# Edge attention over a graph: one stage of the edge loop moved one body later, score transposes moved to another PSUM bank

## The chip, the cores and the metric

One core of one Trainium2 chip runs the whole program. The metric is the device time of one launch in microseconds (us). "Group" below is 512 edges; the edge loop runs over 391 of them.

## The reference

A graph layer on 6250 nodes of 128 features and 200,000 edges of 128 features, with 8 heads of 16 numbers. Cut to what matters here:

```python
ke, ve = layer_norm(x_edge @ Wke), layer_norm(x_edge @ Wve)
rel_k  = layer_norm(concat([ke, k[:, src]]) @ relk_W + relk_b)
qk     = sum(q[:, dst] * rel_k, -1) / 4.0                  # a score per edge and head
lse    = log(segment_sum(exp(qk - m[dst]), dst)) + m       # m: segment_max
rel_v  = layer_norm(concat([ve, v[:, src]]) @ relv_W + relv_b)
h      = (qk - lse[:, dst])[..., None] * rel_v
agg    = segment_sum(h, dst)
z      = layer_norm(relu(agg @ z_W + z_b))
x      = layernorm(x + z)
```

The kernel splits the sum over h in two: the sum of rel_v and the sum of qk * rel_v per node, so that lse can be applied after the edges are done.

## The kernel before, in words

The program has three parts. `start` projects the nodes and codes the edges' targets, `edges` (line 932) is the loop over edges, `tail` makes the log-sum-exp of the scores and the node outputs. The change is in `edges` alone.

Each engine of `edges` runs its own list of bodies, written by `body(c, i, loop)` and ordered by semaphores alone. `every` (line 980) gives 24 bodies written out, a loop of 12 bodies per turn, and the remaining bodies written out. A body c does step s of group c - s for every step s, so a body is a software pipeline slice: different steps of different groups, one after the other. Per group the steps are these.

- SyncE (body from line 1016) loads the edge features `ea` (L1022), the rank features and the gather columns once in three groups (L1038, L1039), four windows of queries `qw` (L1048), and stores the sums `agg` of group c - 12 (L1053) and, once in three groups (a batch), the transposed scores `qkt` (L1058). POOL gathers node rows (L1257).
- TensorE: codes a 0/1 matrix into the bank `misc` (L1100), transposes the edge features into the bank `eat_ps` (L1107), makes the first half of the segment sums of group c - 9 (`sums`, L1078, bank `agg_ps`), the first projection y of group c - 1 (L1085), the second 0/1 matrix into `misc` (L1125), the queries' expansion qx (L1132), the second half of the sums, the second projection u of group c - 3 (L1085), and at the end of each third body the transposes of a batch's scores into `misc` (L1151).
- ScalarE copies and squares what TensorE and VectorE leave, and makes the inverse roots by Ln and Exp. The copies of the sums are L1163, the roots of group c - 7 L1221, L1230 and L1231. The copy of the transposed scores, L1238, is the last of its body, as L1151 is on TensorE. The first write of `misc` in the next body (L1100) waits for it (L1099).
- VectorE has nine instructions per body, in this order: L1275 adds the gathered rows (group c - 5), L1283 makes a part of the score (c - 8), L1292 the products with the queries (c - 6), L1301 the score, written into the last column of `hh` (c - 8), L1310 the sums over a head (c - 6), L1318 the second weight (c - 8), L1327 scales the projection u into `p` (c - 4), L1335 the weighted products `hh` (c - 8), L1345 the sums of squares (c - 2). L1283, L1301, L1318 and L1335 of one group are called the h set below.

Rings: `z` has 3 slots, `zs`, `zr` and `zw` 2, `p`, `hh` and `oh` 6, `agg` 4. The waits that guard a reuse count back by the ring's length, as in L1287 to L1291.

Of the kernel before, what the change touches and what calls it, by code (L numbers as in the profile page):

```python
# [5 lines left out]
P = 128  # L6
N, E, F, H, D = 6250, 200000, 128, 8, 16
C = D - 1
# [923 lines left out]
def edges(nc, a, t):  # L932
# [4 lines left out]
    sb, sem = ph.sb, ph.sem  # L937
    EA, QR, RR, PR, HR, OR, AG, ZR = 4, 6, 3, 6, 6, 6, 4, 3
    ea = sb("e_ea", [P, EA, TILES, F])
# [10 lines left out]
    z = sb("e_z", [P, ZR, TILES, 3 * H, D])  # L950
    zs = sb("e_zs", [P, 2, TILES, 3 * H])
    zln = sb("e_zln", [P, TILES, 2 * H])
    zr = sb("e_zr", [P, 2, TILES, H])
    zw = sb("e_zw", [P, 2, TILES, H, 2])
    qk0 = sb("e_qk0", [P, TILES, H])
# [54 lines left out]
    with nc.Block(no_gpsimd_drain=True) as block:  # L1010
# [55 lines left out]
        def _(pe):  # L1066
# [22 lines left out]
            def body(c, i, loop):  # L1089
                x = c - 4  # L1090
                if is_group(x, loop):
                    n, kb = UNROLL * i + x, (x // BATCH) % FB
                    pe.wait_ge(s_ft[kb], 32 * (i + (x // BATCH) // FB + 1))
                    if loop or x >= 2:
                        pe.wait_ge(s_oh, n - 1)
                    elif x == 1:
                        pe.wait_ge(s_oht, 1)
                    if loop or x >= 6 + BATCH - 1:
                        pe.wait_ge(s_qktc, batch(x - 6 - (BATCH - 1), i) + 1)  # L1099
                    nc.tensor.matmul(misc, t["nfeat"][:], feat[:, kb, (x % BATCH) * GE:(x % BATCH + 1) * GE], start=True, stop=True).then_inc(s_ohtp, 1)  # L1100
                if is_group(c, loop):
                    n, k = UNROLL * i + c, c % EA
                    pe.wait_ge(s_ea[k], 16 * use(c, i, EA) if loop or c < GROUPS - 1 else 16 * use(c, i, EA) + 16)
                    if loop or c >= 1:
                        pe.wait_ge(s_eat, n)
                    for j in range(TILES):
                        last = nc.tensor.transpose(eat_ps[:, j * P:(j + 1) * P], ea[:, k, j, :], ident[:])  # L1107
                    last.then_inc(s_tr, 1)
                sums(c - 9, i, loop, 0)
                x = c - 1  # L1110
                if is_group(x, loop):
                    n = UNROLL * i + x
                    pe.wait_ge(s_eat, n + 1)
                    if loop or x >= 1:
                        pe.wait_ge(s_ysq, n)
                    project(x, i, 0, y_ps, s_y)
                x = c - 5
                if is_group(x, loop):
                    n, k, kb = UNROLL * i + x, x % QR, (x // BATCH) % FB
                    pe.wait_ge(s_oht, n + 2 if loop or x < GROUPS - 1 else n + 1)  # L1120
                    if not loop and x == GROUPS - 1:
                        pe.wait_ge(s_qktc, (x - 5 - (BATCH - 1)) // BATCH + 1)
                    for j in range(TILES):
# [10 lines left out]
                    last.then_inc(s_qx, 1)  # L1134
                sums(c - 9, i, loop, 1)
                x = c - 3
                if is_group(x, loop):
# [3 lines left out]
                    project(x, i, 2 * HC, u_ps, s_u)  # L1141
                x = c - 9
                if is_batch_end(x, loop):
                    n, ng = UNROLL * i + x, groups_in(x, loop)
                    x0 = x - (ng - 1)
                    pe.wait_ge(s_oh, n + 5 if loop or x + 5 <= GROUPS else GROUPS)
                    if loop or x >= BATCH:
                        pe.wait_ge(s_qktc, batch(x, i))
                    h0 = x0 % HR
                    src = hh[:, h0:h0 + ng, :, :, 1, C].rearrange("p g t h -> p (g t h)")  # L1150
                    nc.tensor.transpose(misc[0:H * TILES * ng, 0:P], src, ident[:]).then_inc(s_qkt, 1)  # L1151
            every(pe, body, GROUPS + 9)

        @block.scalar
        def _(act):
# [9 lines left out]
            def body(c, i, loop):  # L1165
# [7 lines left out]
                if is_group(c, loop):  # L1173
# [4 lines left out]
                    nc.scalar.activation(eat[:, c % 4, :], eat_ps, ACT.Copy).then_inc(s_eat, 1)  # L1178
                copy_sums(c - 9, i, loop, 0)
                x = c - 5  # L1180
# [21 lines left out]
                if is_group(x, loop):  # L1202
                    n = UNROLL * i + x
                    act.wait_ge(s_ohp, n + 1)
                    if loop or x >= OR:
                        act.wait_ge(s_agg, 2 * (n - OR) + 2)
                    nc.scalar.activation(oh[:, x % OR, :, :].rearrange("p j n -> p (j n)"), misc, ACT.Relu).then_inc(s_oh, 1)  # L1207
                x = c - 3
                if is_group(x, loop):
# [6 lines left out]
                if is_group(x, loop):  # L1216
                    n = UNROLL * i + x
                    act.wait_ge(s_z, n + 1)
                    if loop or x >= 1:
                        act.wait_ge(s_zw, n)  # L1220
                    nc.scalar.activation(zln[:], zs[:, x % 2, :, 0:2 * H], ACT.Ln, bias=t["eps_c"][:, 0:1], scale=1.0 / D).then_inc(s_zl, 1)  # L1221
                copy_sums(c - 9, i, loop, 1)
                x = c - 7
                if is_group(x, loop):
                    n = UNROLL * i + x
                    act.wait_ge(s_zl, n + 1)
                    if loop or x >= 2:
                        act.wait_ge(s_qk0, n - 1)
                        act.wait_ge(s_h, n - 1)
                    nc.scalar.activation(zr[:, x % 2, :, :], zln[:, :, 0:2 * H:2], ACT.Exp, scale=-0.5).then_inc(s_zr, 1)  # L1230
                    nc.scalar.activation(zw[:, x % 2, :, :, 0], zln[:, :, 1:2 * H:2], ACT.Exp, scale=-0.5).then_inc(s_zw, 1)  # L1231
                x = c - 9
                if is_batch_end(x, loop):
                    b, kb, ng = batch(x, i), (x // BATCH) % 2, groups_in(x, loop)
                    act.wait_ge(s_qkt, b + 1)
                    if loop or x // BATCH >= 2:
                        act.wait_ge(s_qst[kb], 16 * (2 * i + (x // BATCH) // 2))
                    nc.scalar.activation(qkt[0:H * TILES * ng, kb, :], misc[0:H * TILES * ng, 0:P], ACT.Copy).then_inc(s_qktc, 1)  # L1238
            every(act, body, GROUPS + 9)

# [22 lines left out]
        def _(dve):  # L1263
# [5 lines left out]
            def body(c, i, loop):  # L1269
                x = c - 5  # L1270
                if is_group(x, loop):
# [4 lines left out]
                                    in1=rows[:, x % RR, :, :].rearrange("p t (h c) -> p (t h) c", c=C), op=ALU.add).then_inc(s_pt, 1)  # L1276
                x = c - 8
                if is_group(x, loop):
                    n = UNROLL * i + x
                    dve.wait_ge(s_zr, n + 1)  # L1280
                    if loop or x >= 1:
                        dve.wait_ge(s_qk, n)
                    v.tensor_tensor(out=qk0[:], in0=zs[:, x % 2, :, 2 * H:3 * H], in1=zr[:, x % 2, :, 0:H], op=ALU.mult).then_inc(s_qk0, 1)  # L1283
                x = c - 6
                if is_group(x, loop):
# [3 lines left out]
                    if loop or x >= ZR:  # L1289
# [3 lines left out]
                                    in1=qx_ps.rearrange("p (t h d) -> p t h d", t=TILES, d=D), op=ALU.mult).then_inc(s_pq, 1)  # L1293
                x = c - 8
                if is_group(x, loop):
# [7 lines left out]
                if is_group(x, loop):  # L1303
                    n = UNROLL * i + x
                    dve.wait_ge(s_psq, n + 1)
                    dve.wait_ge(s_pq, n + 1)
                    if loop or x >= 2:
                        dve.wait_ge(s_zl, n - 1)
                        dve.wait_ge(s_qk0, n - 1)
                    v.tensor_reduce(out=zs[:, x % 2, :, :], in_=z[:, x % ZR, :, :, 0:C], axis=AX.X, op=ALU.add).then_inc(s_z, 1)  # L1310
                x = c - 8
                if is_group(x, loop):
                    n = UNROLL * i + x
                    dve.wait_ge(s_qk, n + 1)
                    dve.wait_ge(s_zw, n + 1)
                    if loop or x >= 2:
                        dve.wait_ge(s_h, n - 1)
                    v.tensor_tensor(out=zw[:, x % 2, :, :, 1], in0=hh[:, x % HR, :, :, 1, C], in1=zw[:, x % 2, :, :, 0], op=ALU.mult).then_inc(s_w2, 1)  # L1318
                x = c - 4
                if is_group(x, loop):  # L1320
# [3 lines left out]
                    if loop or x >= PR:  # L1324
# [5 lines left out]
                                    op=ALU.mult).then_inc(s_p, 1)  # L1330
                x = c - 8
                if is_group(x, loop):
# [3 lines left out]
                                    in0=p[:, k, :, :, 1, 0:C].rearrange("p t h c -> p (t h) c").unsqueeze(2).to_broadcast([P, TILES * H, 2, C]),  # L1336
                                    in1=zw[:, x % 2, :, :, :].rearrange("p t h s -> p (t h) s").unsqueeze(3).to_broadcast([P, TILES * H, 2, C]),
                                    op=ALU.mult).then_inc(s_h, 1)
                x = c - 2
                if is_group(x, loop):  # L1340
# [4 lines left out]
                    v.tensor_reduce(out=yvar[:, x % 2, :, :], in_=ysq[:, x % 2, :, :].rearrange("p t (h c) -> p t h c", c=C), axis=AX.X, op=ALU.add).then_inc(s_yv, 1)  # L1345
            every(dve, body, GROUPS + 8)
    ph.close([])
# [739 lines left out]
```

## Time and profile before

| | us |
|---|---|
| Median of 3 runs | 3217.0 (3214.11 to 3222.64) |
| The profiled execution, whole | 3220.81 |
| Its span, first to last instruction | 3219.0 |
| VectorE busy | 3006.4 (93%) |
| TensorE matmul busy | 2882.8 (90%) |
| GpSimd busy | 2472.0 (77%) |
| ScalarE busy | 2333.3 (72%) |

The mean granted TensorE clock is 0.962 of full speed. The page is of one execution. A record runs from an instruction's start to its last write, so records of one engine can overlap; the distance from start to start tells an engine's pace.

### The profile page before, as it was taken

To read this page: it belongs to the slowest core of one execution; us is meant where nothing else is said; L and a number is where in the kernel's file an instruction comes from. 1 tells how busy PE (TensorE), PEld (TensorE's weight loads), DVE (VectorE), ACT (ScalarE), POOL (GpSimd) and SP (SyncE) were. 2 spreads that over 40 slices of the span, in tenths; PEclk is the share of its full clock that TensorE was granted. 3 is DMA by queue.
4 is the path that set the end of the run, shared out by engine and by line. 5 is a ranking of instruction groups with operands and counts; after the bars stand their busy time and mean duration, and the time that the engine had idled before them with its cause. 6 is when DMAs were issued, how large, how long until landed. Compare 5 with 4: busy or idle time off the path is not lost. (4 is left out here: it accounts for less than half of the span.)

```text
span 3219.0 us, 74828 instructions
## 1 busy us (share of the span) xinstructions
PE 2882.8 (90%) x18674; PEld 2511.5 (78%) x18870; DVE 3006.4 (93%) x4142; ACT 2333.3 (72%) x5276; POOL 2472.0 (77%) x1854
## 2 busy tenths in 40 slices
PE   4669999999999999999999999999999999985744
PEld 3348888888888888888888888888888888864522
DVE  7869999999999999999999999999999999987645
ACT  2448878888788887888878788787887878853425
POOL 6678888888888888888888888888888888841772
PEclk9889999999999999999999999999999999987866
DMA  4567888888888888888888888888888888855521
GB/s 90 151 178 238 251 250 247 246 249 249 248 249 245 250 249 251 248 246 248 249 250 247 248 247 249 249 248 247 249 249 250 248 249 246 249 167 178 140 83 52
DMA packets 660640, 722.70 MB, mean 225 GB/s; under 512 B 97969, under 2 KB 554278, under 8 KB 659933
## 3 DMA queue, kind: packets, MB, share of 16 engines
q1 hardware_dynamic: 566294, 504.24, 49.2%
q0 software_dynamic: 84896, 211.67, 25.0%
q10 hardware_dynamic: 9383, 6.03, 0.7%
q8 instruction: 25, 0.41, 0.1%
q14 instruction: 42, 0.34, 0.0%
HBM read 482.87 MB, written 237.97 MB: 224 GB/s over the span
## 5 line engine op out<-in xcount | busy, mean ns | idle before, releaser
L1257 POOL DMA_INDIRECT e_rows<-node_table,e_gcol x1564 | 2180.1, 1394 | 485.5 <-issue 476.6
L1085 PE MATMUL banks<-w_edge,e_eat 128*128 128x240 f32 x6256 | 1399.3, 367 | 3.4 <-DVE e_p L1327 2.6
L1085 PEld LDWEIGHTS banks<-w_edge,e_eat 128*128 128x128 f32 x6256 | 1179.5, 190 | 115.6 <-DVE e_p L1327 11.4
L1078 PE MATMUL banks<-e_h,e_oh 128*128 128x256 f32 x3128 | 831.8, 389 | 8.0 <-ACT e_agg L1163 4.8
L1310 DVE TENSOR_REDUCE e_zs<-e_z 128x96 f32<-128x1440 f32 x391 | 646.3, 1653 | 0.2
L1078 PEld LDWEIGHTS banks<-e_h,e_oh 128*128 128x128 f32 x3128 | 536.5, 192 | 54.1 <-ACT e_agg L1163 5.0
L1163 ACT ACTIVATE e_agg<-banks 128x512 f32<-128x512 f32 x782 | 465.2, 595 | 110.2 <-PE banks L1078 109.8
L1345 DVE TENSOR_REDUCE e_yvar<-e_ysq 128x64 f32<-128x960 f32 x391 | 448.4, 1147 | 10.8 <-ACT e_ysq L1193 10.8
L1327 DVE TENSOR_TENSOR e_p<-banks,e_yr 128x960 f32<-128x960 f32 x391 | 449.1, 1148 | 3.6 <-PE banks L1085 3.6
L1335 DVE TENSOR_TENSOR e_h<-e_p,e_zw 128x960 f32<-128x960 f32 x391 | 449.4, 1149 | 0.1
L1275 DVE TENSOR_TENSOR e_p<-e_p,e_rows 128x960 f32<-128x960 f32 x391 | 449.4, 1149 | 0.0
L1172 ACT ACTIVATE e_oht<-banks 128x512 bf16<-128x512 f32 x391 | 233.5, 597 | 282.3 <-remote 143.0
L1193 ACT ACTIVATE e_ysq<-banks 128x960 f32<-128x960 f32 x391 | 379.9, 972 | 50.7 <-PE banks L1085 6.7
L1186 ACT ACTIVATE e_z<-e_p 128x960 f32<-128x960 f32 x391 | 389.8, 997 | 0.0
L1132 PE MATMUL banks<-e_q,e_oht 128*128 128x128 bf16 x4692 | 326.4, 219 | 1.3 <-DVE e_z L1292 1.3
L1107 PE MATMUL banks<-ident,e_ea 128*128 128x128 f32 x1564 | 236.6, 274 | 75.0 <-ACT e_qkt L1238 43.1
L1132 PEld LDWEIGHTS banks<-e_q,e_oht 128*128 128x128 bf16 x4692 | 278.8, 98 | 1.7 <-issue 1.6
L1292 DVE TENSOR_TENSOR e_z<-e_p,banks 128x512 f32<-128x512 f32 x391 | 266.6, 682 | 0.0
L1107 PEld LDWEIGHTS banks<-ident,e_ea 128*128 128x128 f32 x1564 | 193.1, 141 | 77.8 <-DMA e_ea<-in_edge_attr 26.6
L1178 ACT ACTIVATE e_eat<-banks 128x512 f32<-128x512 f32 x391 | 231.2, 591 | 20.2 <-PE banks L1107 20.2
L1207 ACT ACTIVATE e_oh<-banks 128x512 f32<-128x512 f32 x391 | 229.6, 587 | 0.0
L1125 PEld LDWEIGHTS banks<-rank_code,e_feat 128*128 128x128 bf16 x1564 | 120.0, 98 | 46.1 <-ACT e_oht L1172 0.5
(409 smaller groups left out, 2573.6 us busy)
## 6 DMA issues: line engine op xcount, KB each, us to landing
tile_sums<-e_agg SPq DMA_DIRECT2D x391, 512.0 KB
e_q<-q_by_rank SPq DMA_DIRECT2D x1564, 96.0 KB
e_ea<-in_edge_attr SPq DMA_DIRECT2D x390, 256.0 KB
e_rows<-node_table,e_gcol POOLq DMA_INDIRECT x1564
edge_lse<-t_lse_sb SPq DMA_DIRECT2D x14, 448.0 KB, 3.3
edge_qk<-e_qkt SPq DMA_DIRECT2D x130, 48.0 KB
node_table<-n_tb SPq DMA_DIRECT2D x24, 240.0 KB, 2.4
t_x<-edge_qk SPq DMA_DIRECT2D x2, 2240.0 KB
```

Of the source, the lines that this page charges most:

```text
L1078: last = nc.tensor.matmul(agg_ps[:, (j % 2) * AW:(j % 2 + 1) * AW], oh[:, x % OR, j, :], hh[:, x % HR, j, :, :, :].rearrange("p h s d -> p ...
L1085: last = nc.tensor.matmul(out_ps[:, j // 2, (j % 2) * 2 * HC:(j % 2 + 1) * 2 * HC], eat[:, x % 4, j * P:(j + 1) * P], t["w_edge"][:, at:at ...
L1107: last = nc.tensor.transpose(eat_ps[:, j * P:(j + 1) * P], ea[:, k, j, :], ident[:])
L1132: last = nc.tensor.matmul(qx_ps[:, j * F:(j + 1) * F], oht[:, x % 2, j * P:(j + 1) * P], qw[:, k, j, part * F:(part + 1) * F], start=(part ...
L1163: nc.scalar.activation(agg[:, k, 2 * half:2 * half + 2, :].rearrange("p j c -> p (j c)"), agg_ps, ACT.Copy).then_inc(s_ags, 1)
L1186: nc.scalar.activation(z[:, x % ZR, :, 0:2 * H, 0:C], p[:, k, :, :, :, 0:C].rearrange("p t h k c -> p t (h k) c"), ACT.Square).then_inc(s_ ...
L1257: g.indirect_dma_start(out=rows[:, k, j, :], out_offset=None, in_=table, in_offset=bass.IndirectOffsetOnAxis(ap=gcol[:, kb, at:at + 1].bit ...
L1275: v.tensor_tensor(out=p[:, k, :, :, :, 0:C].rearrange("p t h k c -> p (t h k) c"), in0=p[:, k, :, :, :, 0:C].rearrange("p t h k c -> p (t ...
L1310: v.tensor_reduce(out=zs[:, x % 2, :, :], in_=z[:, x % ZR, :, :, 0:C], axis=AX.X, op=ALU.add).then_inc(s_z, 1)
L1327: v.tensor_tensor(out=p[:, k, :, :, :, 0:C].rearrange("p (b t) h k c -> p b (t h k) c", b=2), in0=u_ps.rearrange("p b (h c) -> p b h c", c=C),
L1335: v.tensor_tensor(out=hh[:, x % HR, :, :, :, 0:C].rearrange("p t h s c -> p (t h) s c"), in0=p[:, k, :, :, 1, 0:C].rearrange("p t h c -> p ...
L1345: v.tensor_reduce(out=yvar[:, x % 2, :, :], in_=ysq[:, x % 2, :, :].rearrange("p t (h c) -> p t h c", c=C), axis=AX.X, op=ALU.add).then_in ...
```

## The change

VectorE's h set goes from group c - 8 to c - 9, and with it TensorE's sums and ScalarE's copies of them from c - 9 to c - 10. The order of instructions inside VectorE's body stays. Each of the three engines gets one body more. The rings of `z`, `zs`, `zr` and `zw` get four slots. The transposes of the scores move from the end of TensorE's body to behind the first projection y, and from the bank `misc` to the bank `eat_ps`; ScalarE's copy of them moves from the end of its body to behind L1207. The waits that guarded `misc` against that copy go, and the transposes of the edge features get one in their place. Cut to its core (the same renaming of slots is repeated in the lines left out):

```diff
-    EA, QR, RR, PR, HR, OR, AG, ZR = 4, 6, 3, 6, 6, 6, 4, 3
+    EA, QR, RR, PR, HR, OR, AG, ZR, WR = 4, 6, 3, 6, 6, 6, 4, 4, 4
-    zs = sb("e_zs", [P, 2, TILES, 3 * H])
+    zs = sb("e_zs", [P, WR, TILES, 3 * H])
...
@@ TensorE
-                    if loop or x >= 6 + BATCH - 1:
-                        pe.wait_ge(s_qktc, batch(x - 6 - (BATCH - 1), i) + 1)
                     nc.tensor.matmul(misc, t["nfeat"][:], ...).then_inc(s_ohtp, 1)
...
                     if loop or c >= 1:
                         pe.wait_ge(s_eat, n)
+                    if loop or c >= 11 + BATCH - 1:
+                        pe.wait_ge(s_qktc, batch(c - 11 - (BATCH - 1), i) + 1)
                     for j in range(TILES):
                         last = nc.tensor.transpose(eat_ps[:, j * P:(j + 1) * P], ea[:, k, j, :], ident[:])
...
-                sums(c - 9, i, loop, 0)
+                sums(c - 10, i, loop, 0)
...
                     project(x, i, 0, y_ps, s_y)
+                x = c - 10
+                if is_batch_end(x, loop):
+                    n, ng = UNROLL * i + x, groups_in(x, loop)
+                    x0 = x - (ng - 1)
+                    pe.wait_ge(s_qk, n + 1)
+                    pe.wait_ge(s_eat, UNROLL * i + c + 1 if is_group(c, loop) else GROUPS)
+                    if loop or x >= BATCH:
+                        pe.wait_ge(s_qktc, batch(x, i))
+                    h0 = x0 % HR
+                    src = hh[:, h0:h0 + ng, :, :, 1, C].rearrange("p g t h -> p (g t h)")
+                    nc.tensor.transpose(eat_ps[0:H * TILES * ng, 0:P], src, ident[:]).then_inc(s_qkt, 1)
...
-                    if not loop and x == GROUPS - 1:
-                        pe.wait_ge(s_qktc, (x - 5 - (BATCH - 1)) // BATCH + 1)
...
-                sums(c - 9, i, loop, 1)
+                sums(c - 10, i, loop, 1)
...
-                x = c - 9
-                if is_batch_end(x, loop):
...
-                    pe.wait_ge(s_oh, n + 5 if loop or x + 5 <= GROUPS else GROUPS)
...
-                    nc.tensor.transpose(misc[0:H * TILES * ng, 0:P], src, ident[:]).then_inc(s_qkt, 1)
-            every(pe, body, GROUPS + 9)
+            every(pe, body, GROUPS + 10)
@@ ScalarE
-                copy_sums(c - 9, i, loop, 0)
+                copy_sums(c - 10, i, loop, 0)
...
+                x = c - 10
+                if is_batch_end(x, loop):
+                    b, kb, ng = batch(x, i), (x // BATCH) % 2, groups_in(x, loop)
+                    act.wait_ge(s_qkt, b + 1)
+                    if loop or x // BATCH >= 2:
+                        act.wait_ge(s_qst[kb], 16 * (2 * i + (x // BATCH) // 2))
+                    nc.scalar.activation(qkt[0:H * TILES * ng, kb, :], eat_ps[0:H * TILES * ng, 0:P], ACT.Copy).then_inc(s_qktc, 1)
...
-                    if loop or x >= 2:
-                        act.wait_ge(s_qk0, n - 1)
-                        act.wait_ge(s_h, n - 1)
+                    if loop or x >= WR:
+                        act.wait_ge(s_qk0, n - WR + 1)
+                        act.wait_ge(s_h, n - WR + 1)
...
-            every(act, body, GROUPS + 9)
+            every(act, body, GROUPS + 10)
@@ VectorE, the same edit at each of the four instructions of the h set
-                x = c - 8
+                x = c - 9
...
-                    if loop or x >= 2:
-                        dve.wait_ge(s_zl, n - 1)
-                        dve.wait_ge(s_qk0, n - 1)
+                    if loop or x >= WR:
+                        dve.wait_ge(s_zl, n - WR + 1)
+                        dve.wait_ge(s_qk0, n - WR + 1)
...
-            every(dve, body, GROUPS + 8)
+            every(dve, body, GROUPS + 9)
```

## Rows read from the trace of the kernel before

**Rows 1.** Busy time by stretch, inside the loop; the header names the columns.
```profile
core 0: us, PE busy (x) PEld busy (x) DVE busy (x) ACT busy (x) POOL busy (x), PEclk, DMA share, GB/s
1000.00:1400.00 400.00, 388.76 (x2639) 348.09 (x2667) 400.00 (x528) 321.41 (x725) 328.30 (x236) 1.00 0.83 248
```

**Rows 2.** Timeline of VectorE, one body: start us, length us, line.
```profile
1502.55 0.18 DVE L1283 TENSOR_TENSOR e_qk<-e_zs,e_zr 128x32 f32<-128x32 f32 x1
1502.65 0.68 DVE L1292 TENSOR_TENSOR e_z<-e_p,banks 128x512 f32<-128x512 f32 x1
1503.25 0.21 DVE L1301 TENSOR_TENSOR e_h<-e_qk,e_z 128x32 f32<-128x32 f32 x1
1503.42 1.65 DVE L1310 TENSOR_REDUCE e_zs<-e_z 128x96 f32<-128x1440 f32 x1
...
1505.12 1.15 DVE L1327 TENSOR_TENSOR e_p<-banks,e_yr 128x960 f32<-128x960 f32 x1
1506.18 1.15 DVE L1335 TENSOR_TENSOR e_h<-e_p,e_zw 128x960 f32<-128x960 f32 x1
...
1509.37 0.18 DVE L1283 TENSOR_TENSOR e_qk<-e_zs,e_zr 128x32 f32<-128x32 f32 x1
```

**Rows 3.** Timeline of VectorE where the loop fills.
```profile
223.61 0.68 DVE L1292 TENSOR_TENSOR e_z<-e_p,banks 128x512 f32<-128x512 f32 x1
224.40 1.65 DVE L1310 TENSOR_REDUCE e_zs<-e_z 128x96 f32<-128x1440 f32 x1
...
229.15 0.68 DVE L1292 TENSOR_TENSOR e_z<-e_p,banks 128x512 f32<-128x512 f32 x1
```

**Rows 4.** Timeline of TensorE in the same stretch as rows 2.
```profile
1504.85 0.83 PE L1132 MATMUL banks<-e_q,e_oht 128*128 128x128 bf16 x12
...
1506.44 1.78 PE L1085 MATMUL banks<-w_edge,e_eat 128*128 128x240 f32 x8
...
1508.79 0.39 PE L1100 MATMUL banks<-e_feat,rank_code 128*128 128x512 bf16 x1 [0.46 <-ACT e_qkt L1238]
1509.02 0.60 PE L1107 MATMUL banks<-ident,e_ea 128*128 128x128 f32 x4
...
1515.59 0.60 PE L1107 MATMUL banks<-ident,e_ea 128*128 128x128 f32 x4
```

**Rows 5.** Who waited for whom, 1000 to 2000 us: total us, times, longest.
```profile
PE banks L1107 <- ACT e_qkt L1238: 16.2, 24, 0.7
PE banks L1100 <- ACT e_qkt L1238: 10.4, 25, 0.5
PEld banks L1085 <- DVE e_p L1327: 2.4, 12, 0.2
```

**Rows 6.** Timeline of ScalarE in the same stretch as rows 2.
```profile
1506.79 0.59 ACT L1163 ACTIVATE e_agg<-banks 128x512 f32<-128x512 f32 x1
1507.27 0.24 ACT L1230 ACTIVATE e_zr<-e_zln 128x32 f32<-128x32 f32 x1
...
1508.46 0.27 ACT L1238 ACTIVATE e_qkt<-banks 96x128 f32<-96x128 f32 x1 [0.83 <-PE banks L1151]
```

**Rows 7.** Timeline of SyncE's queue: the store of the sums in that stretch.
```profile
1508.20 0.35 SPq L1053 DMA_DIRECT2D tile_sums<-e_agg  x1
```

**Rows 8.** Timeline of VectorE in the last bodies.
```profile
2875.33 0.19 DVE L1283 TENSOR_TENSOR e_qk<-e_zs,e_zr 128x32 f32<-128x32 f32 x1 [1.05 <-ACT e_zr L1230]
...
2883.97 0.19 DVE L1283 TENSOR_TENSOR e_qk<-e_zs,e_zr 128x32 f32<-128x32 f32 x1 [2.94 <-ACT e_zr L1230]
```

**Rows 9.** Timeline of TensorE in the last bodies.
```profile
2877.11 1.13 PE L1078 MATMUL banks<-e_h,e_oh 128*128 128x256 f32 x4 [0.69 <-ACT e_agg L1163]
2879.30 1.13 PE L1078 MATMUL banks<-e_h,e_oh 128*128 128x256 f32 x4 [1.05 <-DVE e_h L1335]
...
2892.28 2.08 PE L1078 MATMUL banks<-e_h,e_oh 128*128 128x256 f32 x4 [0.69 <-ACT e_agg L1163]
```

**Rows 10.** Busy time by stretch, columns as in rows 1: the last bodies.
```profile
2880.00:2895.00 15.00, 11.16 (x24) 6.25 (x23) 2.81 (x5) 4.23 (x11) 0.00 (x0) 0.54 0.25 100
```

**Rows 11.** L1335 over the whole program: ns shortest/median/longest.
```profile
L1335 DVE TENSOR_TENSOR e_h<-e_p,e_zw x391: 1140/1149/1159, 238.3 to 2884.7; 128x960 f32<-128x960 f32 x196
```

More of the change, by code:

```diff
@@ L950, in edges @@
     z = sb("e_z", [P, ZR, TILES, 3 * H, D])
-    zs = sb("e_zs", [P, 2, TILES, 3 * H])
+    zs = sb("e_zs", [P, WR, TILES, 3 * H])
     zln = sb("e_zln", [P, TILES, 2 * H])
-    zr = sb("e_zr", [P, 2, TILES, H])
-    zw = sb("e_zw", [P, 2, TILES, H, 2])
+    zr = sb("e_zr", [P, WR, TILES, H])
+    zw = sb("e_zw", [P, WR, TILES, H, 2])
     qk0 = sb("e_qk0", [P, TILES, H])
@@ L1141, in body @@
                     project(x, i, 2 * HC, u_ps, s_u)
-                x = c - 9
-                if is_batch_end(x, loop):
-                    n, ng = UNROLL * i + x, groups_in(x, loop)
-                    x0 = x - (ng - 1)
-                    pe.wait_ge(s_oh, n + 5 if loop or x + 5 <= GROUPS else GROUPS)
[L1147 to L1150, printed above, removed]
-                    nc.tensor.transpose(misc[0:H * TILES * ng, 0:P], src, ident[:]).then_inc(s_qkt, 1)
-            every(pe, body, GROUPS + 9)
+            every(pe, body, GROUPS + 10)
         @block.scalar
@@ L1220, in body @@
                         act.wait_ge(s_zw, n)
-                    nc.scalar.activation(zln[:], zs[:, x % 2, :, 0:2 * H], ACT.Ln, bias=t["eps_c"][:, 0:1], scale=1.0 / D).then_inc(s_zl, 1)
-                copy_sums(c - 9, i, loop, 1)
+                    nc.scalar.activation(zln[:], zs[:, x % WR, :, 0:2 * H], ACT.Ln, bias=t["eps_c"][:, 0:1], scale=1.0 / D).then_inc(s_zl, 1)
+                copy_sums(c - 10, i, loop, 1)
                 x = c - 7
@@ L1226, in body @@
                     act.wait_ge(s_zl, n + 1)
-                    if loop or x >= 2:
-                        act.wait_ge(s_qk0, n - 1)
-                        act.wait_ge(s_h, n - 1)
[L1230 to L1238, printed above, removed]
-            every(act, body, GROUPS + 9)
+                    if loop or x >= WR:
+                        act.wait_ge(s_qk0, n - WR + 1)
+                        act.wait_ge(s_h, n - WR + 1)
+                    nc.scalar.activation(zr[:, x % WR, :, :], zln[:, :, 0:2 * H:2], ACT.Exp, scale=-0.5).then_inc(s_zr, 1)
+                    nc.scalar.activation(zw[:, x % WR, :, :, 0], zln[:, :, 1:2 * H:2], ACT.Exp, scale=-0.5).then_inc(s_zw, 1)
+            every(act, body, GROUPS + 10)
         @block.gpsimd
@@ L1282, in body @@
                         dve.wait_ge(s_qk, n)
-                    v.tensor_tensor(out=qk0[:], in0=zs[:, x % 2, :, 2 * H:3 * H], in1=zr[:, x % 2, :, 0:H], op=ALU.mult).then_inc(s_qk0, 1)
+                    v.tensor_tensor(out=qk0[:], in0=zs[:, x % WR, :, 2 * H:3 * H], in1=zr[:, x % WR, :, 0:H], op=ALU.mult).then_inc(s_qk0, 1)
                 x = c - 6
@@ L1293, in body @@
                                     in1=qx_ps.rearrange("p (t h d) -> p t h d", t=TILES, d=D), op=ALU.mult).then_inc(s_pq, 1)
-                x = c - 8
+                x = c - 9
                 if is_group(x, loop):
@@ L1306, in body @@
                     dve.wait_ge(s_pq, n + 1)
-                    if loop or x >= 2:
-                        dve.wait_ge(s_zl, n - 1)
-                        dve.wait_ge(s_qk0, n - 1)
-                    v.tensor_reduce(out=zs[:, x % 2, :, :], in_=z[:, x % ZR, :, :, 0:C], axis=AX.X, op=ALU.add).then_inc(s_z, 1)
-                x = c - 8
+                    if loop or x >= WR:
+                        dve.wait_ge(s_zl, n - WR + 1)
+                        dve.wait_ge(s_qk0, n - WR + 1)
+                    v.tensor_reduce(out=zs[:, x % WR, :, :], in_=z[:, x % ZR, :, :, 0:C], axis=AX.X, op=ALU.add).then_inc(s_z, 1)
+                x = c - 9
                 if is_group(x, loop):
@@ L1315, in body @@
                     dve.wait_ge(s_zw, n + 1)
-                    if loop or x >= 2:
-                        dve.wait_ge(s_h, n - 1)
-                    v.tensor_tensor(out=zw[:, x % 2, :, :, 1], in0=hh[:, x % HR, :, :, 1, C], in1=zw[:, x % 2, :, :, 0], op=ALU.mult).then_inc(s_w2, 1)
+                    if loop or x >= WR:
+                        dve.wait_ge(s_h, n - WR + 1)
+                    v.tensor_tensor(out=zw[:, x % WR, :, :, 1], in0=hh[:, x % HR, :, :, 1, C], in1=zw[:, x % WR, :, :, 0], op=ALU.mult).then_inc(s_w2, 1)
                 x = c - 4
@@ L1330, in body @@
                                     op=ALU.mult).then_inc(s_p, 1)
-                x = c - 8
+                x = c - 9
                 if is_group(x, loop):
@@ L1336, in body @@
                                     in0=p[:, k, :, :, 1, 0:C].rearrange("p t h c -> p (t h) c").unsqueeze(2).to_broadcast([P, TILES * H, 2, C]),
-                                    in1=zw[:, x % 2, :, :, :].rearrange("p t h s -> p (t h) s").unsqueeze(3).to_broadcast([P, TILES * H, 2, C]),
+                                    in1=zw[:, x % WR, :, :, :].rearrange("p t h s -> p (t h) s").unsqueeze(3).to_broadcast([P, TILES * H, 2, C]),
                                     op=ALU.mult).then_inc(s_h, 1)
```

## The prediction

> **What bounds the kernel now.** I read the busy time by stretch first. In a stretch of the edge loop VectorE is busy for all 400 of 400 us and TensorE for 388.76 at full granted clock [rows 1]. Both look full, so the stretch doesn't say which of them paces the loop. The timeline does. VectorE's body starts anew every 6.82 us (1502.55 to 1509.37), and each distance from start to start inside it fits the instruction's own length [rows 2]: 0.60 us for 512 elements and 1.06 us for 960 make 1.03 ns per element and some 0.07 us fixed, and by that line the 32 elements of L1283 give 0.10 us, as shown. L1335, L1345 and L1275 together take 3.19 us, three times 1.06. The one distance above the line is L1301 to L1310, 0.17 us instead of 0.10. L1310 needs L1292's result, from the same engine. Where the loop fills and no L1301 stands between, L1310 starts 0.79 us after L1292; in the loop it is 0.77 us [rows 2, 3]. So those 0.07 us are VectorE waiting for itself. No part of a body is a wait for another engine.
>
> TensorE tells the other half. Its plain body takes 6.57 us (1509.02 to 1515.59) [rows 4], less than 6.82. After each third body it stands still for ScalarE's copy of the scores L1238, 0.46 us in the row shown [rows 4]. In 1000 us (1000 / 6.82 = 147 groups, 49 batches of three) such idle time is 16.2 + 10.4 = 26.6 us, 0.54 us a batch [rows 5]. What TensorE loses there it wins back in two bodies at 0.25 us each, and then it stands at VectorE's heels: the second projection starts at 1506.44, right behind L1327, which ends at 1505.12 + 1.15 = 1506.27 [rows 2, 4], and waits of this kind are only 2.4 us in 1000 [rows 5]. TensorE is thus a near second, faster by 0.07 us a body or less with its stalls. It is VectorE that sets the end.
>
> **The change, part by part.**
>
> *The waits between TensorE and ScalarE.* The transposes of the scores and their copy leave the end of the body. That removes 0.54 us per batch of TensorE's idle time, 0.18 us a body, and ScalarE's idle time before L1238, 0.83 us in the row shown [rows 6]. Neither is on the path: VectorE never waits in the loop. Worth 0. TensorE then waits about 0.2 us more per body for L1327, ahead of the second projection. That is what is late next, and it costs nothing while VectorE is full.
>
> *The transposes in their new place.* The same transposes and copies, one of each per batch. In TensorE's queue sit behind them the second 0/1 matrix, the expansion qx, the second sums and the projection u. Their new waits are for L1301 of the body before, for ScalarE's copy of this body's edge features, which the projection y just ahead has already awaited, and for the last batch's copy, three bodies old. All are over. VectorE's L1292 needs qx of the body before: L1132 ends at 1504.85 + 0.83 = 1505.68, L1292 of the next body starts 6.82 us after 1502.65, at 1509.47 [rows 2, 4]. The cover is 3.8 us, and the transposes with their weights take some 0.3. The new wait of the edge features' transposes for the copy is over too: that copy stands in mid-body, these at the start of the next. Worth 0. If TensorE lost more than its 0.25 us spare in every body, VectorE would begin to wait; it gains instead.
>
> *The h set one body later.* Same instructions, same order, so 6.82 us a body as before. ScalarE's roots get more time. Now L1230 ends at 1507.51 and VectorE's L1283 takes them at 1509.37 [rows 2, 6], a cover of 1.9 us and the narrowest behind VectorE that I find. It becomes 1.9 + 6.8 = 8.7 us. The ring of `p` is now just long enough: L1327 overwrites the slot that L1335 read in the body before, not two bodies before. That is 8 instructions earlier on the same engine, some 5.7 us, so free. `z` read by L1301 three bodies after L1292 wrote it needs the fourth slot; given.
>
> *SyncE's queue.* It stores the sums of group c - 12 and now finds them copied one body later. Behind the store wait the edge features and the queries. The store that went out at 1508.20 [rows 7] would now need the copy of about the same body, which ends at 1506.79 + 0.59 = 1507.38 [rows 6]. It is still 0.8 us ahead of it, and the scores' copy placed before it adds 0.3 at most. Worth 0. If that cover went, a store would be late by some tenths, and the edge features behind it are needed bodies later.
>
> *Fill.* VectorE is full before the first h set comes. A body without it takes 229.15 - 223.61 = 5.54 us [rows 3], 1.28 less than a full one. One more body of that kind now stands in front, and one more h set behind. The sum is the same: 0.
>
> *Drain.* Here the order matters. Before, VectorE waits twice for ScalarE's roots, 1.05 and 2.94 us [rows 8], but what ends last is TensorE's chain of sums against ScalarE's copies: group 388's first half starts at 2879.30 behind L1335, and group 390's second half at 2892.28 [rows 9]. After, VectorE comes to body 396 without the wait of 1.05 us and with one h set less behind it, at 2875.33 - 1.05 - 1.28 = 2873.0. That body's instructions up to L1335 took 3.9 us before (2875.33 to the 2879.24 at which TensorE was released), so the products of group 387 stand at 2876.9. Two halves of sums at 1.13 + 0.69 = 1.82 us [rows 9] bring group 388 to 2880.5, where before it began at 2879.30. From there the chain is as long as before. The shift is +1.2 us. TensorE's clock is an uncertainty: 0.54 of full speed at the end (the lower of its two levels, 1.2 GHz, for most of it) after a stretch in which it was often idle [rows 10], and four matmul records take 2.08 us instead of 1.13 [rows 9]. Two halves fewer or more at the low level shift the end by 1.9 us. Lower bound: both VectorE waits come back, -4.0 us. Upper bound: a whole body, +6.8 us. I take +1.2, since it follows the rows closest.
>
> *The sum.* The profiled execution took 3220.81 us (span 3219.0, 1.8 us around it). 0 + 0 + 0 + 0 + 1.2 gives 3222.0. That execution is 3.8 us above the median of 3217.0, so the median should come to 3218.
>
> The Trainium skill, VectorE: DVE Perf Modes, section "The DRAIN you can't avoid", says that each instruction waits for the pipe to empty whether or not a semaphore stands between, and its rules for authors ask for fewer instructions, not fewer waits. By that rule, with the count of nine kept, the change is worth nothing in the loop however many waits it loosens; the uniform 1.06 us distances agree.
>
> **The rivals.**
>
> *A, faster: TensorE is the pace after all.* For it: 388.76 of 400 us busy, and VectorE's records overlap, so a wait under 0.09 us wouldn't show as idle. TensorE's three bodies would come to 3 x 6.57 plus a transpose of some 0.1, 19.8 us instead of 20.45, so 0.22 us a body, 391 times: 86 us, 3131 us. Against it: VectorE's bodies are equal to 0.01 us while TensorE's differ by half a microsecond, and hidden time is at most those 0.07 us of [rows 2]. If only these went, 27 us, 3190. Chance 0.04.
>
> *B, slower: placement.* The fourth slot of `z` and the longer small rings move every buffer allocated behind them in SBUF, `hh`, `oh` and `agg` among them. L1335 alone spreads over 1140 to 1159 ns [rows 11], so lengths aren't quite fixed. If the four 960-wide instructions took the longest of these, that is 4 x 10 ns a body, 15.6 us, 3233. It decides from 9.65 / 391 = 25 ns a body on. Against it: nothing in the trace ties a length to an address. Chance 0.06.
>
> *C, slower: TensorE's clock falls in the loop.* Its idle time comes in 0.2 us pieces in each body instead of one of 0.5 in each third. The records of [rows 9] grow 2.08 / 1.13 = 1.84 times at the low level; 6.57 us would become 12.1, and TensorE the bound. For a tenth of the bodies: 39 x 5.3 = 206 us, 3424. Against: the idle time in total is the same, since VectorE's pace is, and the clock is 1.00 with it [rows 1]. Chance 0.01.
> The Trainium skill, TensorE: Matmul & The Clock Gate, section on HAM oscillation, tells of a kernel whose frequent micro-idles between matmul groups made the clock swing; that is this rival, and no row of the loop agrees so far.
>
> *D, same side: the drain costs a full body,* +6.8 us, because the clock falls early and every copy is awaited: 3224. Chance 0.06.
>
> **How the numbers follow.** About 0.3%, 9.65 us, is what a measurement of this kernel can tell from no change. My forecast (0.83) and D (0.06) lie within it: 0.89. Faster is A, 0.04. Slower is B and C, 0.07. The predicted time is the forecast's, 3218. The range takes the drain's bounds, 3213 to 3224, and adds some 2 to 3 us for the spread of runs, 3214 to 3223 around 3217: 3211 to 3227. That leaves out A, B and C and the edges.
>
> **What would show it.** In the loop VectorE's L1283 still comes every 6.82 us, with 0.10, 0.60 and 0.17 us to the next starts. TensorE's and ScalarE's waits around L1238 and L1151 are gone, and the projection L1085 waits for L1327 in nearly every body, about 0.2 us. TensorE's bodies are all near 6.82 us; clock 1.00. In the drain no wait of L1283 in body 396, and the last L1078 starts 1 to 3 us later than the same distance from the loop's start before. It would be wrong if VectorE's period is below 6.80 (then A) or above 6.84 (then B, or a new wait, whose releaser the view of waits names).

## The result and the profile after

The changed kernel takes 3245.5 us (median of 9 runs, 3239.8 to 3256.0) against 3216.2 us: the ratio is 1.0094, 95% interval 1.0081 to 1.0107. It is slower by some 29 us. The profiled execution took 3246.7 us, its span is 3244.9.

Busy time by stretch, changed kernel, the line that answers to [rows 1]:

```profile
1000.00:1400.00 400.00, 385.77 (x2601) 346.60 (x2629) 396.69 (x524) 313.99 (x715) 286.80 (x234) 1.00 0.82 246
```

VectorE now stands still for 3.3 of 400 us, where it never did before. Where that time comes from is in the timeline. The changed kernel's lines are numbered a little differently: L1282, L1291 and L1309 on VectorE are L1283, L1292 and L1310 of the kernel before, and L1162 and L1171 on ScalarE are L1163 and L1172. VectorE around one turn of the loop (12 bodies), to be held against [rows 2]:

```profile
1504.29 0.18 DVE L1282 TENSOR_TENSOR e_qk<-e_zs,e_zr 128x32 f32<-128x32 f32 x1
1504.39 0.68 DVE L1291 TENSOR_TENSOR e_z<-e_p,banks 128x512 f32<-128x512 f32 x1
1504.98 0.21 DVE L1300 TENSOR_TENSOR e_h<-e_qk,e_z 128x32 f32<-128x32 f32 x1
1505.97 1.65 DVE L1309 TENSOR_REDUCE e_zs<-e_z 128x96 f32<-128x1440 f32 x1 [0.78 <-ACT e_z L1185]
...
1507.95 1.16 DVE L1326 TENSOR_TENSOR e_p<-banks,e_yr 128x960 f32<-128x960 f32 x1 [0.20 <-ACT e_yr L1220]
...
1525.96 0.18 DVE L1282 TENSOR_TENSOR e_qk<-e_zs,e_zr 128x32 f32<-128x32 f32 x1
...
1532.77 0.19 DVE L1282 TENSOR_TENSOR e_qk<-e_zs,e_zr 128x32 f32<-128x32 f32 x1
```

A body away from that place still takes 6.81 us (1525.96 to 1532.77), as forecast. In this one VectorE waits for ScalarE's squares, 0.78 us, and for its roots, 0.20. ScalarE in the same stretch:

```profile
1496.98 0.23 ACT L1237 ACTIVATE e_zw<-e_zln 128x32 f32<-128x32 f32 x1
1500.87 0.60 ACT L1171 ACTIVATE e_oht<-banks 128x512 bf16<-128x512 f32 x1 [3.66 <-issue]
1501.37 0.59 ACT L1177 ACTIVATE e_eat<-banks 128x512 f32<-128x512 f32 x1
1504.45 0.60 ACT L1162 ACTIVATE e_agg<-banks 128x512 f32<-128x512 f32 x1 [2.50 <-issue]
```

L1237 is the last instruction of the loop's last body and L1171 the first of its first. Between them, and once more two activations later, ScalarE stands still for 3.66 and 2.50 us with "issue" as the releaser: nothing in the trace held it but the next instruction itself. The waits between 1000 and 2000 us show it once a turn (12 turns):

```profile
ACT e_agg L1162 <- issue: 35.4, 13, 3.3
ACT e_oht L1171 <- issue: 33.0, 13, 3.7
PE banks L1078 <- ACT e_agg L1162: 27.0, 12, 2.7
```

TensorE is stopped by ScalarE's late copy of the sums, 2.3 us a turn, and VectorE after it. The third place is the page's list of DMA queues, which gives packets, MB and share of time. Those marked "instruction" carry the program's own code; by these rows q14's packets are of 8192 bytes and q8's of 16384. Before, then changed:

```profile
q8 instruction: 25, 0.41, 0.1%
q14 instruction: 42, 0.34, 0.0%
```

```profile
q14 instruction: 187, 1.53, 0.1%
q8 instruction: 26, 0.43, 0.1%
```

There are 145 packets more in q14, 4.8 in each of the 30 turns; 62 packets fall between 1000 and 2000 us, where the kernel before has none. The view of DMAs cut to ScalarE's two idle times above (1497.2 to 1500.9 and 1501.9 to 1504.5 us) has one such packet in each:

```profile
q14 instruction: 1, 0.01, 1.7%
q14 instruction: 1, 0.01, 0.9%
```

My reading was that ScalarE's code is loaded again each turn. The trace doesn't say for which engine a packet is; the runs below settle that.

### The profile page after: what moved, and what is told of

Its sections match the earlier page's. It is cut to its first block and busy times, and to the rows that moved or that the text cites. A ratio compares the mean times of both kernels' runs of the same rounds, so it can differ in the third digit from the quotient of the medians.

```text
span 3244.9 us, 75242 instructions
## 1 busy us (share of the span) xinstructions
PE 2897.1 (89%) x18674; PEld 2531.2 (78%) x18870; DVE 3008.4 (93%) x4142; ACT 2313.5 (71%) x5276; POOL 2256.6 (70%) x1854
## 5 line engine op out<-in xcount | busy, mean ns | idle before, releaser
L1256 POOL DMA_INDIRECT e_rows<-node_table,e_gcol x1564 | 1965.4, 1257 | 725.6 <-issue 451.4
L1085 PEld LDWEIGHTS banks<-w_edge,e_eat 128*128 128x128 f32 x6256 | 1194.3, 192 | 116.2 <-DVE e_p L1326 14.8
L1309 DVE TENSOR_REDUCE e_zs<-e_z 128x96 f32<-128x1440 f32 x391 | 646.2, 1653 | 4.2 <-ACT e_z L1185 3.6
L1162 ACT ACTIVATE e_agg<-banks 128x512 f32<-128x512 f32 x782 | 464.9, 595 | 180.2 <-PE banks L1078 95.2
L1171 ACT ACTIVATE e_oht<-banks 128x512 bf16<-128x512 f32 x391 | 233.5, 597 | 364.9 <-PE banks L1098 151.4
L1326 DVE TENSOR_TENSOR e_p<-banks,e_yr 128x960 f32<-128x960 f32 x391 | 449.5, 1150 | 21.1 <-issue 16.4
L1291 DVE TENSOR_TENSOR e_z<-e_p,banks 128x512 f32<-128x512 f32 x391 | 266.8, 682 | 0.4 <-PE banks L1141 0.4
L1177 ACT ACTIVATE e_eat<-banks 128x512 f32<-128x512 f32 x391 | 231.5, 592 | 26.9 <-PE banks L1107 26.7
L1134 PE MATMUL banks<-rank_code,e_feat 128*128 128x128 bf16 x1564 | 151.2, 219 | 0.0
```

What stands on the lines that cost most here:

```text
L1085: last = nc.tensor.matmul(out_ps[:, j // 2, (j % 2) * 2 * HC:(j % 2 + 1) * 2 * HC], eat[:, x % 4, j * P:(j + 1) * P], t["w_edge"][:, at:at ...
L1162: nc.scalar.activation(agg[:, k, 2 * half:2 * half + 2, :].rearrange("p j c -> p (j c)"), agg_ps, ACT.Copy).then_inc(s_ags, 1)
L1256: g.indirect_dma_start(out=rows[:, k, j, :], out_offset=None, in_=table, in_offset=bass.IndirectOffsetOnAxis(ap=gcol[:, kb, at:at + 1].bit ...
L1309: v.tensor_reduce(out=zs[:, x % WR, :, :], in_=z[:, x % ZR, :, :, 0:C], axis=AX.X, op=ALU.add).then_inc(s_z, 1)
L1326: v.tensor_tensor(out=p[:, k, :, :, :, 0:C].rearrange("p (b t) h k c -> p b (t h k) c", b=2), in0=u_ps.rearrange("p b (h c) -> p b h c", c=C),
```

## The experiments

The places of instructions named below are counted in each engine's list in the built program. ScalarE's loop has 319 instructions and starts at place 708 before; changed, it has 318 and starts at 700. The bodies written out ahead of it lost two copies of sums and one of scores with their waits, 8 instructions, because all of them moved a body later and so into the loop. Only instructions ahead of a loop were added in e1 to e4, e11 and e12. The traces bear out the loops' lengths: they hold 319 instructions of ScalarE per turn before and 318 changed. The places are my count of the program; no trace shows them. The added lines shift the line numbers of these runs, by 4 on TensorE and by 6 on VectorE and ScalarE (by 4 on ScalarE in e11). The edit, on one engine alone, where two waits make one instruction and N is the number of instructions (in e11 the engine is `dve`, not `act`):

```diff
         turns = (GROUPS - 1 - PEEL) // UNROLL
+        for _ in range(2 * N if eng is act else 0):
+            eng.wait_ge(s_eat, 1)
         with eng.Fori(0, turns) as i:
```

**e1: changed, 8 instructions ahead of ScalarE's loop.**

> The changed kernel with 8 more instructions on ScalarE between its written-out bodies and its loop (each two waits on the semaphore eat_copied that are long over). They put the loop's first instruction at place 708 of ScalarE's program, where it stood before; the change had it at 700. Theory P (where the loop's code lies decides whether its instructions are fetched again each turn: 8192-byte instruction packets in the loop, about 5 a turn, and ScalarE idle with no releaser at the turn's start): no instruction packets inside the loop, no such idle time, 3214 to 3221 us. Theory W (the later h set, the smaller rings' waits or the transposes in mid-body cost it themselves): 8 waits change nothing, 3240 to 3252 us.

Measured: 3218.0 us, ratio 1.0002 (0.9993 to 1.0011), and the packets of before. Theory P holds, theory W falls: the whole loss is the place of the code, and the change itself is worth nothing.

```profile
q14 instruction: 42, 0.34, 0.0%
```

Its waits and its busy time are those of the change as the prediction meant it:

```profile
ACT e_oht L1177 <- PE banks L1102: 75.9, 74, 1.1
PEld banks L1089 <- DVE e_p L1332: 50.4, 147, 0.4
```

```profile
1000.00:1400.00 400.00, 398.48 (x2625) 344.92 (x2655) 400.00 (x529) 318.43 (x725) 328.55 (x235) 1.00 0.82 248
```

VectorE is full again, no wait for L1238's copy is left [rows 5], and TensorE's weight load (PEld) waits for VectorE's L1327 (here L1332) in each of 147 bodies, 0.34 us.

**e2: before, 120 instructions ahead of ScalarE's loop.**

> The kernel before with 120 such instructions on ScalarE ahead of its loop: 120 is 128 less 8, and 128 instructions of 64 bytes fill one packet of 8192 bytes, so the loop starts as far from a packet's edge as in the changed kernel. Nothing of the change is in it. Theory P: about 5 instruction packets a turn, ScalarE idle some 6 us at the start of each of 30 turns, 3240 to 3255 us. Theory W: 3214 to 3225 us, the waits once cost some 5 us at most.

Measured: 3334.1 us, ratio 1.0366 (1.0351 to 1.0380). The kernel before, with nothing of the change, has the same packets and the same two idle times at a turn's start:

```profile
q14 instruction: 189, 1.54, 0.1%
```

```profile
1374.45 0.60 ACT L1178 ACTIVATE e_oht<-banks 128x512 bf16<-128x512 f32 x1 [4.09 <-issue]
...
1376.58 0.60 ACT L1169 ACTIVATE e_agg<-banks 128x512 f32<-128x512 f32 x1 [1.05 <-issue]
```

So P holds from this side too. The size was missed: 117 us, not 25 to 40. A packet's length earlier, so at the same place within a packet, the changed kernel loses 29. The change makes the kernel bear such idle time better, by 88 us.

**e3: changed, 64 instructions.**

> The changed kernel with 64 such instructions. ScalarE's loop has 318 instructions, 2.5 packets. In the changed kernel the second idle time comes 3 activations into the turn, so the loop starts some 10 instructions ahead of a packet's edge and lies in 4 packets. 64 later it starts some 74 ahead of one less (54 into a packet) and lies in 3. Theory P with the number of packets as its measure: 3214 to 3222 us. Theory W: 3240 to 3252 us.

Measured: 3217.6 us, ratio 0.9997 (0.9987 to 1.0008), 42 packets of 8192 bytes. As P says.

**e4: before, 80 instructions.**

> The kernel before with 80 such instructions. The loop then starts some 80 instructions into a packet, far from both edges, and lies in 4 packets (80 + 319 is 399, more than 384). Theory P with the number of packets as its measure: 3240 to 3255 us, with the second idle time later in the turn than in the changed kernel. If instead the nearness of an edge to the loop's start decides, or Theory W: 3214 to 3223 us.

Measured: 3275.1 us, ratio 1.0178 (1.0161 to 1.0195), 187 packets. The number of packets over which the loop lies, 3 or 4, fits every run, and how near the loop's start is to an edge does not. Where the packets' edges lie is itself inferred, from the second idle time and from e1 and e12. The part about a later second idle time is not borne out: between 1350 and 1365 us there is only one.

```profile
1354.59 0.60 ACT L1178 ACTIVATE e_oht<-banks 128x512 bf16<-128x512 f32 x1 [3.96 <-issue]
```

With more than 40 instructions to run up to the first edge, the next packet seems to come in time; that is argued, not shown. Nor is it worked out why one idle time of some 4 us costs this kernel 58 us in all, 1.9 a turn.

**e12: changed, 4 instructions.**

> The changed kernel with 4 instructions ahead of ScalarE's loop, place 704. In the changed kernel the loop's second idle time falls between L1177 and L1162, its instructions 6 to 8, so the packet's edge is there and the loop starts 120 to 122 into a packet. With 4 it starts 124 to 126 into it, two to four instructions short of the edge, and still lies in 4 packets. Theory P: about 5 instruction packets a turn, 3235 to 3260 us; only the whole 8 free it.

Measured: 3301.8 us, ratio 1.0263 (1.0243 to 1.0284), 187 packets. The edge lies more than 4 and at most 8 instructions on, as the trace's second idle time had it. The size was missed again: 85 us, where the changed kernel lost 29. The second idle time now falls one activation earlier, in front of the copy of the edge features, which feeds the projection y, instead of the copy of the sums.

```profile
1359.70 0.60 ACT L1177 ACTIVATE e_oht<-banks 128x512 bf16<-128x512 f32 x1 [2.63 <-issue]
1363.91 0.60 ACT L1183 ACTIVATE e_eat<-banks 128x512 f32<-128x512 f32 x1 [3.61 <-issue]
```

```profile
PE banks L1131 <- ACT e_eat L1183: 43.3, 12, 4.1
```

TensorE stands 3.6 us a turn here, 2.3 in the changed kernel.

**e11: before, 90 instructions ahead of VectorE's loop.**

> The kernel before with 90 instructions ahead of VectorE's loop and none on ScalarE. If VectorE's program lies in its packets as ScalarE's does (real place about 60 beyond the place in the list), its loop of 277 instructions starts 119 into a packet and lies in 4 instead of 3. Theory P for every engine: about 5 instruction packets a turn, and the engine that sets the end idles itself, 4 to 7 us a turn, 120 to 210 us more: 3340 to 3430 us. If the offset is another one or VectorE's code isn't fetched that way: 3217 us and 42 packets of 8192 bytes in all.

Measured: 3360.8 us, ratio 1.0447 (1.0424 to 1.0470). The rule holds for VectorE, and there the idle time is on the path itself:

```profile
1380.47 1.16 DVE L1281 TENSOR_TENSOR e_p<-e_p,e_rows 128x960 f32<-128x960 f32 x1 [0.97 <-issue]
...
1384.40 0.69 DVE L1298 TENSOR_TENSOR e_z<-e_p,banks 128x512 f32<-128x512 f32 x1 [2.67 <-issue]
```

**Why the same idle time costs 117 us before and 29 after: e5 and e6.** The change's halves alone, each at the bad place. e5 is the changed kernel with the transposes back at the end of the body:

```diff
-                    nc.tensor.transpose(eat_ps[0:H * TILES * ng, 0:P], src, ident[:]).then_inc(s_qkt, 1)
...
                     project(x, i, 2 * HC, u_ps, s_u)
+                    pe.wait_ge(s_oh, n + 6 if loop or x + 6 <= GROUPS else GROUPS)
+                    nc.tensor.transpose(misc[0:H * TILES * ng, 0:P], src, ident[:]).then_inc(s_qkt, 1)
```

> Half of the change: the h set, the sums and their copies one body later, with the rings of four; the transposes of the scores stay at the end of the body in the bank misc. ScalarE's loop starts at place 700 of its program by itself, as in the changed kernel, so this half alone moves the code. Theory P: about 5 instruction packets a turn and slower than before. Theory P with L1283's narrow cover as the reason why the kernel before loses 117 us at this place (its VectorE waited 37.5 us in 1000 for the roots L1230) and the changed one 29: this half widens that cover, so it is near the changed kernel, 3240 to 3260 us. If the changed kernel bears the idle time better because TensorE has more to spare, this half gains little of it: over 3290 us.

e6 is the kernel before with the transposes in mid-body (`x = c - 9`) and, as in e2, 120 instructions ahead of ScalarE's loop.

> The other half: the transposes of the scores and their copy in mid-body in the bank eat_ps, the h set where it was before, with 120 instructions ahead of ScalarE's loop, so that it starts at place 828, as in e2, a packet's length behind the changed kernel's 700. Theory P with L1283's cover: VectorE waits for the roots as in e2, 3310 to 3340 us. With TensorE's spare time as the reason: under 3290 us.

Measured: e5 3326.1 us (ratio 1.0344, 1.0320 to 1.0369), e6 3287.0 us (1.0205, 1.0188 to 1.0222). My theory that L1283's narrow cover makes the difference falls. In e5 the wait for the roots (37.5 us between 1000 and 2000 us in e2) is gone, the time is not won, and VectorE waits for the squares instead, and some 13 us more ahead of L1292 and L1327:

```profile
DVE e_zs L1310 <- ACT e_z L1186: 27.5, 12, 2.7
```

The other half gains 47 us of e2's loss, the h set 8, and the two together 88. In e6 VectorE still waits for the roots, 25.7 us. What the transposes' half gives, by my reading, is TensorE's spare time, so that it catches up with VectorE again after a turn's start; the later h set pays only on top of that. The next two runs test it.

**e9 and e10: take that spare time away.** The matmul of 512 columns into `misc` twice, at the bad place and, as the control, at the good one:

```diff
+                    nc.tensor.matmul(misc, t["nfeat"][:], feat[...], start=True, stop=True)
                     nc.tensor.matmul(misc, t["nfeat"][:], feat[...], start=True, stop=True).then_inc(s_ohtp, 1)
```

> The changed kernel, ScalarE's loop at place 700, with the matmul of 512 columns into misc (L1098) issued twice in each body: some 0.22 us more of TensorE per body, about what it had to spare beside VectorE (6.82 - 6.60). Theory S (ScalarE's idle time of some 6 us a turn stops TensorE for 3 to 4 us, and VectorE pays what TensorE can't make up from its spare time over the 12 bodies of a turn): nothing is made up, 3.6 to 3.9 us a turn as in e2 and e5, 3325 to 3350 us. If it is the rings of four and the later h set together that take up the idle time, TensorE's spare time has no part and this stays near 3245 us, 3260 at most.

> The control for e9: the same added matmul with 8 instructions ahead of ScalarE's loop. TensorE's body comes to 6.57 + 0.22 + a third of a transpose, 6.82 to 6.85 us, level with VectorE: 3217 to 3235 us, no instruction packets in the loop.

Measured: e9 3314.9 us (1.0309, 1.0291 to 1.0326), e10 3218.8 us (1.0006, 0.9997 to 1.0016). The added work costs nothing alone, and the bad place costs 96 us with it, 29 without it. Theory S holds in kind: with the rings of four and the later h set in place, the loss still comes back once TensorE has no time to spare. The time is 10 us under its range.

**e7 and e8: what the removed stalls are worth where VectorE doesn't hide them.** L1335 makes only the first half of its products; the ones with the score are left out:

```diff
-v.tensor_tensor(out=hh[:, x % HR, :, :, :, 0:C]..., in1=zw[:, x % 2, :, :, :]..., op=ALU.mult)
+v.tensor_tensor(out=hh[:, x % HR, :, :, 0, 0:C]..., in1=zw[:, x % 2, :, :, 0]..., op=ALU.mult)
```

> The kernel before with half of L1335: the products with the score (the second half of hh's columns) are left out and stay at the 1.0 of a start value. VectorE's body falls by 480 elements, 0.50 us, to 6.32 us. TensorE's three bodies with their stall, 3 x 6.57 + 0.74 = 20.45 us, become the bound: 6.75 to 6.82 us a body, so 3190 to 3217 us. If something else paced it, POOL's gathers for one, it stays at 3217.

> The changed kernel with the same half left out and with 8 instructions ahead of ScalarE's loop, so that nothing is fetched in it. If the removed stalls are a true gain of TensorE's that VectorE hides, TensorE's body is 6.57 us and a share of the transposes, 6.60 to 6.65, and this is 50 to 70 us under e7. If another engine or the gathers hold the loop, the two are equal.

Measured: e7 3209.3 us (0.9972, 0.9959 to 0.9986), e8 3132.9 us (0.9730, 0.9714 to 0.9746), 76 us apart, above the 50 to 70 expected. Busy time by stretch, e7 first:

```profile
1000.00:1400.00 400.00, 391.85 (x2669) 349.69 (x2668) 381.40 (x531) 321.26 (x723) 252.14 (x236) 1.00 0.84 249
```

```profile
1000.00:1400.00 400.00, 400.00 (x2752) 360.82 (x2751) 393.10 (x545) 329.00 (x745) 254.11 (x243) 1.00 0.85 256
```

TensorE's stalls before are real: in e7, between 1000 and 2000 us, it is busy for 978.9 us and waits for 21.1 ahead of L1100, which is the whole time.

```profile
PE banks L1100 <- ACT e_qkt L1238: 15.3, 36, 0.5
PE banks L1100 <- issue: 5.8, 13, 0.4
```

So TensorE with its stalls was only 8 us faster than VectorE (3217.3 against 3209.3 us), and in the whole kernel VectorE hid all that the removal gains (e1). Without the stalls TensorE never rests (400 of 400 us). e8 has both halves of the change, so the 76 us are not split between them; e7's VectorE also waits 40.3 us for the roots (L1230), and e8's does not.

## Why the prediction was wrong

**The step that failed** is "Fill", put at 0. It says that one more body without the h set stands in front and one more set behind, "The sum is the same: 0". For VectorE's time that is true. But the same move took 8 instructions out of ScalarE's written-out bodies, so its loop started 8 places earlier, across the edge of an instruction packet, and lay in 4 packets instead of 3. Code was loaded in each turn and ScalarE stood still for it, worth 27.5 us: 3245.5 us against e1's 3218.0 with the 8 instructions put back. The prediction has no term for code. The time is outside its range of 3211 to 3227 us by some 18, and on the side to which it gave 0.07.

**The change itself** went as worked out, once the code lay as before (e1). VectorE's body stayed at 6.82 us. The waits around L1238 and L1151 went, and worth 0 was right for each. TensorE's wait for L1327 came in every body, 0.34 us instead of some 0.2. That row is of its weight load, and why it is longer than worked out isn't shown.

**The drain** was mis-sized. The execution profiled for e1 filled the loop 0.8 us earlier, so the two are compared from VectorE's first L1292, at 222.78 in e1 and 223.61 before [rows 3]:

```profile
222.78 0.68 DVE L1297 TENSOR_TENSOR e_z<-e_p,banks 128x512 f32<-128x512 f32 x1
```

The VectorE part came as worked out: no wait in body 396, whose L1283 started at 2872.0 in e1 (worked out: 2873.0, less those 0.8), and the last h set waited 1.21 us instead of 2.94 [rows 8]. But in e1 the sums' matmuls stayed at 1.10 to 1.13 us to the end instead of 2.08 [rows 9], the records of the upper clock level; the forecast had taken the lower one over from the kernel before. So the last half of the sums started at 2889.80, by this count 1.7 us earlier than before, not 1.2 later:

```profile
2889.80 1.13 PE L1082 MATMUL banks<-e_h,e_oh 128*128 128x256 f32 x4 [0.58 <-ACT e_agg L1168]
```

**The rivals.** A (TensorE sets the pace) was false for this kernel. Its price for TensorE's pace was good: 3131 us worked out, 3132.9 measured in e8, where VectorE is shortened and TensorE does set it. B named placement, but of buffers in SBUF, at 3233 us; e1 has the same buffers as the changed kernel and loses nothing, so B falls. C (the clock in the loop falls by TensorE's small idle pieces) falls: in e1, where TensorE's waits come in every body, the granted clock is 1.00 from 400 to 2860 us. In the changed kernel the clock did fall in the loop, but behind the pauses for code, as the next part shows.

**The chain of the loss** is shown from the load to ScalarE's idle time (e1 to e4, e12) and from there to TensorE's spare time (e9). Its size isn't worked out in full. In the changed kernel TensorE loses 2.3 us a turn to the late copy and the kernel 29 / 30 = 1.0; in e9 both numbers are 2.3 and 3.2, in e12 3.6 and 2.8. A part that these leave out is TensorE's clock. Before, in e1 and in e10 it stays at its upper level from 400 to 2800 us. In the changed kernel it falls to the lower one (0.50) behind some of the turns' starts:

```profile
1420.77 1.13 PE L1078 MATMUL banks<-e_h,e_oh 128*128 128x256 f32 x4 [2.54 <-ACT e_agg L1162]
1421.73 3.14 PE L1085 MATMUL banks<-w_edge,e_eat 128*128 128x240 f32 x8
1426.56 1.78 PE L1085 MATMUL banks<-w_edge,e_eat 128*128 128x240 f32 x8
```

```profile
1422.00:1425.00 3.00, 3.00 (x9) 2.28 (x8) 1.45 (x3) 2.45 (x9) 2.39 (x3) 0.50 0.40 105
```

After 2.54 us of idle time the same eight matmuls take 3.14 us, not 1.78. The traces' clock records add up to 34 us at the lower level between 400 and 2800 us in the changed kernel, 48 in e9 and 89 in e12 (there the mean over the stretch is 0.98). Half of that is lost work, as an estimate 0.6, 0.8 and 1.5 us a turn. With it TensorE's loss in e9, which has nothing to spare, comes to 3.1 us a turn beside the kernel's 3.2. No run tests the clock's share alone. Nor is it shown why the h set helps only together with the transposes.

## What to carry to other kernels

When a change moves steps across the boundary between written-out bodies and a loop, count the instructions ahead of the loop on every engine, also where nothing on the path changes. An idle time with "issue" as its releaser once a turn, together with instruction packets inside the loop, is code being loaded; a few instructions ahead of the loop settle whether it is. A kernel with two engines almost level has no way to make up such a pause: here some 0.2 us a body of spare time on the second one decided between 29 and 96 us (the changed kernel and e9).

## What the runs showed of the hardware that I had not expected

- ScalarE's loop of 318 or 319 instructions, 2.5 packets of 8192 bytes, was not loaded again in its turns if it lay in 3 packets (place 708 changed and before, 764 changed), and some 4.8 packets a turn were loaded if it lay in 4 (700, 704, 788, 828). VectorE's loop of 277 behaved so too (place 865 against 955: 42 and 188 packets).
  The Trainium skill, Perfetto Trace Analysis, section "Per-instruction lifecycle", gives 64 bytes for an instruction, so 128 to a packet. The runs agree: 120 more (e2, 189 packets) brought the loading that 8 fewer did (the changed kernel, 187).
  The Trainium skill, Trainium Architecture — The Big Picture, section "The software stack", has the instruction streams loaded into each engine when the program is loaded. The traces show that this is not the only load: 62 of the changed kernel's 187 packets came between 1000 and 2000 us.
- ScalarE's pauses at a turn's start took 3.7 + 2.5 us in the row shown, and 4 instructions more ahead of the loop, with which the second pause fell ahead of another activation (the changed kernel's L1177 instead of L1162), moved the cost from 29 to 85 us.
- A pause for code on one engine can pull down the clock of another: TensorE's granted clock was 0.50 from 1422 to 1425 us in the changed kernel, right behind a turn's start, and 1.00 from 400 to 2860 us in e1.
- GpSimd's gathers have no fixed length. Before, they took 1394 ns in the mean and GpSimd never waited for VectorE between 1000 and 2000 us; in the changed kernel, where it waited for VectorE for 126.9 us in that stretch, 1257 ns. Why wasn't tried.
